# GpSimd's gathers wait for nearer chunks: TensorE's sums in layer 0, VectorE's scalar products in layer 1

### What does this kernel compute?

```python
# layer 0: normalized graph convolution, 32 features
deg_out = segment_sum(ones, src, num_segments=n)
deg_in = segment_sum(ones, dst, num_segments=n)
h = features * rsqrt(maximum(deg_out, 1.0))[:, None]
agg = segment_sum(h[src], dst, num_segments=n)
agg = agg * rsqrt(maximum(deg_in, 1.0))[:, None]
out = relu(agg @ weight + bias)
...
# layer 1: weights of each edge from its own features, products with the gathered rows
h = relu(edge_feat @ W1 + b1)
w_000, w_011, w_101, w_110 = split((h @ W2 + b2).reshape(e, 4, 8, 8))
m0 = ALPHA * (einsum('ei,eio->eo', s[src] * sh0[:, None], w_000)
              + C110 * einsum('eim,em,eio->eo', v[src], sh1, w_110))
m1 = ALPHA * (einsum('ei,em,eio->eom', s[src], sh1, w_011)
              + einsum('eim,eio->eom', v[src] * sh0[:, None, None], w_101))
out0 = segment_sum(m0, dst) + SI_SCALE * (s @ si_w0)
out1 = segment_sum(m1, dst) + SI_SCALE * einsum('nim,io->nom', v, si_w1)
...
# whole: x = x + layer0(relu(layernorm(x))); x = x + layer1(relu(layernorm(x)))
```

### What does the change do?

Three waits of GpSimd ahead of a chunk's gathers. In the opening part, chunk c (from 4 on) also waits until 3c - 11 histogram batches are summed. In layer 0, it also waits until TensorE has summed the chunk three back (beside the chunks put aside) or two back (alone). In layer 1 it waits for the scalar products of the chunk two back in place of four back. No other instruction changes.

```diff
@@ -432,13 +432,17 @@
             def kept_four_before(c, j):
 
                 wait(pool, kept, c - RING + 1)
-
-            def used_in(first_unit, per_iteration, position):
-
+                if not isinstance(c, int) or c >= RING:
+                    pool.wait_ge(hist_used, 3 * c - 11)
+
+            def used_in(first_unit, per_iteration, position, behind):
 
                 def free(i):
-                    return lambda c, j: pool.wait_ge(
-                        onehot1_ready, first_unit + per_iteration * i + position[j] + 3)
+                    def slot(c, j):
+                        pool.wait_ge(onehot1_ready, first_unit + per_iteration * i + position[j] + 3)
+                        k = RING + j - behind
+                        pool.wait_ge(seg1_done, first_unit + per_iteration * (i + k // RING) + position[k % RING] + 1)
+                    return slot
                 return free
 
 
@@ -449,8 +453,8 @@
 
             pool.wait_ge(table1_out, 16)
             gather(EARLY_ITERS, table1, EARLY_ITERS, kept_four_before)
-            beside = used_in(0, len(UNITS), [UNITS.index((0, j)) for j in range(RING)])
-            alone = used_in(A_UNITS, RING, range(RING))
+            beside = used_in(0, len(UNITS), [UNITS.index((0, j)) for j in range(RING)], 3)
+            alone = used_in(A_UNITS, RING, range(RING), 2)
             with pool.Fori(0, A_ITERS - 1) as i:
                 gather(i, table1, i + (EARLY_ITERS + 1), beside(i))
             gather(A_ITERS - 1, table1, A_ITERS + EARLY_ITERS, beside(A_ITERS - 1), taken(True))
@@ -462,7 +466,7 @@
 
             pool.wait_ge(table2_out, 16 * BLOCKS)
             over_iterations(pool, lambda i: gather(
-                i, table2, i + ITERS, lambda c, j: wait(pool, d_ready, c - RING + 1)))
+                i, table2, i + ITERS, lambda c, j: wait(pool, d_ready, c - 1)))
 
         @block.scalar
         def _(act):
```

### What does the profiler show before the change?

How to read it: one execution, slowest core, us unless ns; L and a number is a source line. 1 busy time by engine, 2 the same in 40 slices (tenths; PEclk the granted TensorE clock), 3 DMA queues, 4 the chain that set the end, 5 groups by cost and what they waited for, 6 DMA issues and landing times.

```text
span 6236.7 us, 73271 instructions
## 1 busy us (share of the span) xinstructions
PE 3910.1 (63%) x19290; PEld 2618.7 (42%) x19375; DVE 3201.2 (51%) x6090; ACT 738.0 (12%) x2428; POOL 3106.2 (50%) x3222
## 2 busy tenths in 40 slices
PE   1069333333465555556658888787777878778887
PEld 0047222223232222223335555555555545555555
DVE  2058433223443443333446666666666666566666
ACT  0000000000000000000032222222212222122222
POOL 7710455555444444555454555555455555455553
PEclk9999955555677777777777787878878787788777
DMA  1100111111000000000101111111111111111110
GB/s 41 16 2 0 41 26 29 26 26 29 17 14 14 15 15 14 15 15 15 17 17 20 20 21 20 19 20 21 19 19 20 21 19 20 19 20 20 20 19 13
DMA packets 237464, 120.99 MB, mean 19 GB/s; under 512 B 148880, under 2 KB 224721, under 8 KB 237329
## 3 DMA queue, kind: packets, MB, share of 16 engines
q0 software_dynamic: 102912, 52.90, 5.9%
q1 hardware_dynamic: 123241, 48.20, 3.4%
q10 hardware_dynamic: 11280, 19.53, 0.9%
HBM read 115.44 MB, written 4.92 MB: 19 GB/s over the span
## 4 chain that ended last, share of the span: by engine, by line
another core or an unknown queue 35%; PE 33%; issue 14%; DVE 11%; DVEq 5%; ACT 3%; DMA 0%; ACTq 0%; SPq 0%
PE ps L719 10%; PE ps L600 8%; PE ps L707 5%; PE ps L584 5%; PE ps L634 2%; DVE prod_a L948 2%; DVEq L912 2%; DVE prod_a L957 1%; PE ps L622 1%; DVEq L911 1%; ACT q L552 1%; ACT hid L540 1%; PE ps L666 1%; PE ps L753 1%
## 5 line engine op out<-in xcount | busy, mean ns | idle before, releaser
L427 POOL DMA_INDIRECT g<-table,idx x2960 | 2848.1, 962 | 2990.0 <-DMA idx<-src_chunks 1042.6
L719 PE MATMUL ps<-w_s,hid 128*128 128x256 f32 x3328 | 1116.7, 489 | 356.7 <-ACT hid L540 294.5
L719 PEld LDWEIGHTS ps<-w_s,hid 128*128 128x128 f32 x3328 | 767.9, 242 | 922.8 <-issue 408.4
L907 DVE TENSOR_TENSOR acc_a<-acc_a,ps 33x68 f32 (+1 forms) x416 | 91.2, 219 | 1668.6 <-remote 1492.6
L1152 DVE TENSOR_REDUCE msg_b<-prod_b 128x128 f32<-128x1024 f32 x416 | 827.0, 1988 | 0.0
L634 PE MATMUL ps<-split_s,prod_a 128*128 128x512 bf16 x1512 | 559.1, 451 | 170.5 <-DVE prod_a L948 105.5
L707 PE MATMUL ps<-ef,w_s 32*64 32x512 f32 x832 | 538.1, 727 | 52.9 <-issue 48.5
L540 ACT ACTIVATE hid<-ps,b_s 64x512 f32<-64x512 f32 x416 | 282.9, 680 | 2374.6 <-remote 1431.3
L1136 DVE TENSOR_TENSOR prod_b<-ps,q 128x768 f32<-128x768 f32 x416 | 395.0, 950 | 282.9 <-remote 252.7
L584 PE MATMUL ps<-acc_b 128*128 128x100 bf16 x1664 | 317.4, 371 | 333.6 <-issue 192.2
L600 PE MATMUL ps<-onehot,g 128*33 128x68 f32 x2816 | 276.1, 271 | 356.8 <-issue 227.8
(11 more groups left out here) (127 smaller groups left out, 2944.4 us busy)
## 6 DMA issues: line engine op xcount, KB each, us to landing
g<-table,idx POOLq DMA_INDIRECT x2960
ef<-edge_t SPq DMA_DIRECT2D x208, 128.0 KB, 2.3
ef<-src_rows ACTq DMA_DIRECT2D x31, 512.0 KB
prod_b<-src_rows SPq DMA_DIRECT2D x112, 64.0 KB
idx<-src_chunks SPq DMA_DIRECT2D x416, 4.0 KB
g<-x_rows,idx POOLq DMA_INDIRECT x256
sh<-sh_chunks SPq DMA_DIRECT2D x208, 16.0 KB
table<-hn ACTq DMA_DIRECT2D x1, 1600.0 KB, 7.4
```

Of the source, the lines that this page charges most:

```text
L427: pool.indirect_dma_start(out=g[:, j, t, 0:FEAT], out_offset=None, in_=table, in_offset=bass.IndirectOffsetOnAxis(ap=idx[:, j, t:t + 1], a ...
L719: mm = pe.matmul(w_ps[h][:, t, :], hid[:, h, P * t:P * t + P], w2_s[:, :], start=True, stop=True)
```

### How long did it take before?

| what | before |
|---|---|
| median of 3 runs | 6237.61 us |
| the profiled execution's own time | 6238.53 us |
| its span | 6236.7 us |
| TensorE matmul busy | 3910.1 us (63%) |
| VectorE busy | 3201.2 us (51%) |
| GpSimd busy | 3106.2 us (50%) |
| ScalarE busy | 738.0 us (12%) |
| granted TensorE clock, mean | 0.764 |
| GpSimd idle, its next gather released by an index load | 1042.6 us |

### What was expected?

It took TensorE's late semaphore updates during back-to-back gathers as the bound, with no engine full. Sum: 6238 - 135 (opening) - 60 (layer 0 beside) - 210 (layer 0 alone) + 160 (layer 1) = 5993, say 5990 us; range 5790 to 6210 us.

### What happened to the run time?

Faster: a run takes 7.4% less time than it did.

The changed kernel takes 5774.73 us (median of 8 runs, 5754.84 to 5810.51) against 6245.52 us for the kernel before in the same comparison: a ratio of 0.9258, 95% interval 0.9232 to 0.9284. It is faster by about 470 us. The profiled execution took 5769.68 us, its span 5767.9 us, at a mean granted TensorE clock of 0.769 (0.764 before).

A forecast was written before the change was run, and what follows sets the result against it.

The forecast's parts named there:

- layer 1's loss: Layer 1: steps go from 14.64 to about 15.4 us a chunk, 208 x 0.8 = 160 us lost.
- the overlap of gathers and histogram in the opening: Opening: 10 us of gathers and 9 us of batches overlap a quarter to a half, 14 to 15 us a chunk, 135 us saved.
- late signals of TensorE in long runs of gathers: Where the change acts: TensorE's semaphore updates arrive late during back-to-back gathers; 16 matmuls in 50 us against 265 afterwards.
- no engine is full where the gathers run: Where the change acts: no engine is full, so late semaphore updates limit the kernel; no size given.
- Layer 0 beside the early chunks: Layer 0 beside the early chunks: pairs of gathers are pulled apart somewhat, 60 us saved.
- Layer 0 alone: Layer 0 alone: each sum releases one chunk's gathers (8.75 us); 13.2 becomes some 11.3 us a chunk, 210 us saved.
- one locked step of 15.5 us: Layer 1: the 15.54 us step, where scalar products release a chunk's gathers and TensorE loses 4.39 us, becomes the rule.
- The way to the slower side: Landings bind TensorE in layer 0, opening gains half, layer 1 15.6 us a chunk: about 6370 us; slower by over 0.3%: 0.11.

### Why was the prediction right in its mechanism and missed the size?

The main cause of the measured gain is this: while GpSimd issues indirect gathers without a break, TensorE's signals reach VectorE and ScalarE late, and the new waits put breaks into the gathers. Breaks alone, tied to nothing of TensorE (each chunk's gathers waiting for the previous chunk's to land, a pause of some 2.2 us), took the kernel before to 5033 us, a ratio of 0.813, a larger gain than the whole change's 0.926. Breaks too short to matter, of one small instruction behind each chunk (0.36 us in a stretch of layer 1, up to 1.9 us in the opening while a signal was due), left it at 1.001. The clock is not the cause: between 200 and 250 us the granted clock is 1.00 in each of these kernels, whether TensorE does 16 matmuls or 245. In layer 1 the pause went with a granted clock of 0.86 in place of 0.79; TensorE's busy time a matmul fell from 0.215 to 0.199 us, which at some 53 of them a chunk is, as an estimate, at most 0.8 of the 2.5 us that it saved there.

The prediction was 5990 us with a range of 5790 to 6210 us; the measured 5774.73 us lies just below it. The steps that failed are two terms of its sum: layer 1's loss, put at 160 us where the profiles show 77, and the overlap of gathers and histogram in the opening, put at a gain of 135 us where 190 came. Point by point:

- That late signals of TensorE in long runs of gathers are the limit was right. In 50 us of the opening TensorE did 16 matmuls before and 189 after; with the kernel before and a pause of 2.2 us behind each chunk 245, with 3.3 us of other work there 241, with one small instruction there again 16. That no engine is full where the gathers run was right as well: in layer 1 TensorE, the busiest, was at matmuls for 79% of the time.
- Opening: 135 us were forecast as saved, 190 us were. The step that failed is the overlap of a chunk's gathers (10 us) with three batches (9 us), put at a quarter to a half, 14 to 15 us a chunk. Between 104 and 209 us GpSimd's pauses came 26 us apart, every second chunk, which is 13 us a chunk, and later 12 us: the histogram went on through most of the gathers and was held only near their end.
- Layer 0 beside the early chunks: 60 us were forecast, 105 us were saved. This term had no row under it and was a guess; it was too small, and no run shows this part by itself.
- Layer 0 alone: 11.3 us a chunk were forecast, 11.1 us measured, 210 us against 230 us. The sum behind it, one chunk of gathers (8.75 us) and a release about 2 us after them, held in the mean and not chunk by chunk: the trace has 84 breaks of over 0.5 us for 112 chunks, some behind one chunk and some behind two.
- Between the layers 20 us were saved that the sum did not have. They go with layer 1's wait: with that wait put back the stretch takes 74 us again, as before. There, under the old wait, the first four chunks' gathers of layer 1 run on without a break beside TensorE's transposes, whose signals ScalarE waits for; under the new one they stop after two chunks.
- Layer 1: a loss of 160 us was forecast, the profiles show 77 us, and putting the wait back gains about 75 us by the ratios, net of the 20 us between the layers; as layer 1 with the old wait took 2979 to 3050 us in three profiles, 77 us is itself only good to some tens. The direction was right; the step that failed took one locked step of 15.5 us for the rule. After the change 74 of the 207 steps lie between 15.4 and 15.8 us, but others take 12.7 or 14.8 us, and pairs of 9.3 and about 20 us average 14.8 us, so that the mean is 15.01 us. The locked step comes from TensorE's signals falling into a run of gathers that starts at the scalar products: with that run broken in the middle the mean fell to 12.08 us.
- The way to the slower side, that later landings would bind TensorE in layer 0, did not come: layer 0 alone gained 230 us.

All five errors in size point the same way: 55 + 45 + 20 + 20 + 83 = 223 us, which is nearly the whole distance of 225 us from the forecast sum of 5993 us to the profile's 5768 us.

The rows also show how the change falls short of what was there to take. It makes breaks as a side effect, by waiting for something of TensorE, and in layer 1 by a wait that starts most runs of eight gathers at the same point of the step (119 of 208 by the profile, 32 before), with TensorE's sum and hidden layer inside the run.

The Trainium skill, page "Perfetto Trace Analysis", section "DMA Instruction — SWDGE (GPSIMD)", says that the profiler's end of such an instruction is when the descriptors are written and not when the data has moved. The trace agrees: with 3.3 us of other work behind each chunk, a gather that ended at 110.03 us was followed by the copy of its landed rows at 111.55 us, 1.5 us later.

### What carries over to other kernels?

When GpSimd issues many indirect DMAs, look for waits that several engines end together shortly after the last gather of a run: if they are for TensorE's results, break up the run before tuning anything else. Here a pause of 2.2 us per 8 gathers was worth 19% of the kernel, uneven shorter breaks, of up to 1.9 us while a signal was due, were worth nothing, and a wait that merely shifts whole runs can lock them over the very signals that the step needs. Where a wait is put in for its order, measure beside it a pause tied to nothing: it tells whether the order pays or the pause.

### What did the hardware show that was not expected?

TensorE's completion signals came about 39 us late, and VectorE waited up to 43.6 us for one, while GpSimd issued indirect gathers of 128 rows every 1.25 us, although the DMA engines were busy only 0.10 of the time and TensorE itself stood idle. The matmuls done between 200 and 250 us were 16 with gaps of 0.30 us throughout, 16 with uneven gaps of at most 1.8 us while a signal was due, 245 with one of 2.2 us behind each chunk and 241 with one of 3.3 us. It is the unbroken quiet that makes the difference there, with 1.9 us too short and 2.2 us enough, and not the quiet in all: the 50 us held 32 gathers with one small instruction behind each chunk, where 16 matmuls were done, and 31 with the pause of 2.2 us, where 245 were. This had not been foreseen. The profile has no name for what releases such a wait ("remote"), and what inside the chip holds the signal stays open, as does what let it go after about 39 us while the gathers went on.
